# Splitting expert weights outside the expert loop: a ring of five weight groups instead of four

**Trace summary.** The page is one execution under the profiler, slowest core; times in us unless marked ns, Lnnn a source line. Parts: engine busy times, 40 slices in busy tenths (PEclk is TensorE's granted clock), DMA queues, the critical chain, the costliest instruction groups (busy, mean ns, idle before and its releaser), DMA issues.

```text
span 257.9 us, 3244 instructions; the slowest of 8 cores (256.6 to 257.9 us)
## 1 busy us (share of the span) xinstructions
PE 211.4 (82%) x1104; PEld 115.9 (45%) x1104; DVE 220.1 (85%) x261; ACT 162.9 (63%) x282; POOL 157.5 (61%) x101
## 2 busy tenths in 40 slices
PE   1999959259776789889997986976977878899994
PEld 0555525025333344445553543543534444466662
DVE  2488659999999978596999999999999999984554
ACT  4415366974354804698875847857767676698980
POOL 1010000236676510102899999999999999999970
PEclk9998999856999999999999999999999999999999
DMA  6996910053425271200021440440342200000000
GB/s 151 288 323 244 286 39 0 4 119 59 91 63 84 74 311 50 113 4 0 0 95 70 163 145 22 163 163 18 147 163 79 85 4 0 0 0 3 0 0 29
DMA packets 6945, 23.54 MB, mean 91 GB/s; under 512 B 1026, under 2 KB 4370, under 8 KB 4882
## 3 DMA queue, kind: packets, MB, share of 16 engines
q1 hardware_dynamic: 6930, 23.35, 28.6%
HBM read 23.13 MB, written 0.21 MB: 91 GB/s over the span
## 4 chain that ended last, share of the span: by engine, by line
issue 36%; PE 26%; POOL 13%; DVE 11%; ACT 9%; DMA 4%; POOLq 0%; DVEq 0%
PE pair L389 9%; POOL m_lo L370 7%; POOL hc L353 5%; ACT m L702 3%; PE ysum L556 3%; DMA cs<-c_rows 2%; PE ysum L552 2%; PE ysum L553 2%; DVE hs L897 2%; DVE m L991 2%; PE pair L526 2%; PE pair L527 1%; PE pair L533 1%; DMA tw<-tok_w_dram 1%; PE pair L424 1%
## 5 line engine op out<-in xcount | busy, mean ns | idle before, releaser
L370 POOL TENSOR_TENSOR m_lo<-m,m_hi 128x742 f16<-128x742 f32 x61 | 128.5, 2141 | 18.8 <-DVE m_hi L994 16.8
L708 ACT CAST m_hi<-m 128x742 f16<-128x742 f32 x61 | 48.9, 811 | 31.3 <-DVE m L991 31.3
L991 DVE TENSOR_TENSOR m<-m,pair 128x742 f32<-128x742 f32 x64 | 56.5, 917 | 12.3 <-ACT m L702 12.3
L702 ACT ACTIVATE m<-pair,cols 128x371 f32<-128x371 f32 x126 | 64.6, 573 | 3.5 <-PE pair L533 3.2
L258 DVE SCALAR_TENSOR_TENSOR w_split<-stage,w_split 128x2048 f16<-128x2048 f32 x16 | 49.3, 3084 | 0.4 <-ACT w_split L249 0.2
L526 PE MATMUL pair<-x_hi,w_split 128*128 128x371 f16 x126 | 40.1, 321 | 4.4 <-ACT m L702 4.4
L556 PE MATMUL ysum<-m_lo,w_split 128*128 128x371 f16 x128 | 31.0, 324 | 13.1 <-POOL m_lo L370 12.3
L553 PE MATMUL ysum<-m_hi,w_split 128*128 128x371 f16 x128 | 40.9, 320 | 0.0
L552 PE MATMUL ysum<-m_hi,w_split 128*128 128x371 f16 x128 | 40.8, 322 | 0.0
L527 PE MATMUL pair<-x_hi,w_split 128*128 128x371 f16 x126 | 40.0, 321 | 0.0
L533 PE MATMUL pair<-x_lo,w_split 128*128 128x371 f16 x126 | 30.2, 321 | 0.1
(11 more groups left out here) (200 smaller groups left out, 241.1 us busy)
## 6 DMA issues: line engine op xcount, KB each, us to landing
stage<-w_dram SPq DMA_DIRECT2D x16, 1024.0 KB, 6.0
cs<-c_rows SPq DMA_DIRECT2D x16, 185.5 KB, 3.9
x_all<-x_dram SPq DMA_DIRECT2D x8, 187.5 KB, 6.2
mats<-mats_dram SPq DMA_DIRECT2D x1, 688.0 KB, 9.0
tap_rows<-conv_rows_dram SPq DMA_DIRECT2D x1, 384.0 KB
tw<-tok_w_dram SPq DMA_DIRECT2D x1, 320.0 KB, 3.6
sel<-sel_dram SPq DMA_DIRECT2D x1, 256.0 KB, 9.5
out_dram<-sq SPq DMA_DIRECT2D x1, 185.5 KB, 2.4
```

Of the source, the lines that this page charges most:

```text
L370: pool.tensor_tensor(m_lo[n % SPLIT_BUFS][:], m[n % BUFS][:], m_hi[n % SPLIT_BUFS][:], ALU.subtract).then_inc(signal["m_lo_made"], 1)
L702: act.activation(m[n % BUFS][:, h, :], up_banks(n)[h][:, 0:T], ACT.Gelu, scale=-1 / (XSCALE * WSCALE), bias=col["b1"][:, k:k + 1]).then_in ...
L708: act.copy(m_hi[n % SPLIT_BUFS][:], m[n % BUFS][:]).then_inc(signal["m_hi_made"], 1)
L991: dve.tensor_tensor(m[n % BUFS][:], m[n % BUFS][:], halves_of(spread_bank[1 - grp % 2][:, 0:T]), ALU.mult).then_inc(signal["m_made"], 1)
```

**Timings so far.**

| what | before |
|---|---|
| median time | 260.06 us |
| profiled execution: time, span of its slowest core | 260.43 us, 257.9 us |
| the stretch from 128 to 160 us: PE, DVE, ACT, POOL busy | 27.06, 32.00, 21.84, 31.70 us |
| the stretch from 222 to 247 us: PE, DVE, ACT, POOL busy | 23.81, 16.76, 21.52, 24.86 us |
| granted TensorE clock from 128 us to 222 us | 1.00 |
| the scan's exponentials (dA, ScalarE, 32 of them) | 17.2 us busy, 16.0 us idle before them, behind DVE hs |
| waits for m_lo from 128 to 222 us: PE, PEld | 11.1, 19.3 us |
| first and last of the loop's downward matmuls | 124.3 us, 254.1 us |

**Reference program.**

```python
def _tdnn(x, W, b, gamma, beta):                      # part 1, over all 8 sequences
    K = W.reshape(OUT_DIM, CONTEXT, IN_DIM).transpose(1, 2, 0)
    y = conv(x, K, VALID) + b
    mean, var = moments of y over axes (0, 1)
    return relu((y - mean) * (gamma * rsqrt(var + EPS)) + beta)

def _L0_attn_ref(x, ...):                             # part 2, a selective scan with 16 states
    x_in, z = split(einsum('bld,ed->ble', x, in_proj_w))
    xc = silu(depthwise_conv3(x_in) + conv_b)
    delta, B_mat, C_mat = split(einsum('bli,ei->ble', xc, x_proj_w))
    delta = softplus(delta @ dt_w.T + dt_b)
    dA = exp(delta[..., None] * A)
    x_c = (delta * xc)[..., None] * B_mat[:, :, None, :]
    h = scan over l:  h[l] = dA[l] * h[l-1] + x_c[l]
    y = einsum('blis,bls->bli', h, C_mat) + xc * D_param
    y = layernorm(y * silu(z)) * ln_g + ln_b
    return einsum('bli,di->bld', y, out_w)

def _L0_ffn_ref(x, ...):                              # part 3, 64 experts, hidden 256, the best 42
    top_w, top_idx = top_k(softmax(x @ router_w + router_b), 42)
    comb = scatter(softmax(top_w))                    # tokens x experts, zero where not chosen
    h = gelu(einsum('td,edh->teh', x, w1) + b1)
    y = einsum('teh,ehd->ted', h, w2) + b2
    return einsum('ted,te->td', y, comb)

h = _tdnn(x)                                          # x: (8, 375, 128) float32
h = h + _L0_attn_ref(layernorm(h))
h = h + _L0_ffn_ref(layernorm(h))                     # (8, 371, 128)
```

**Modification.** The ring has five slots. Parts 4 to 9 are now loaded and split mostly before the loop. For parts 4 and 5, ScalarE scales the staged data in place and casts the high half (two operations a part, before states 4 and 8 of the scan), and GpSimd subtracts in eight pieces of 256 columns each, behind its product hc of states 3 to 14. The high halves of parts 6, 7 and 8 are made by ScalarE at state 11, after the scan and after the second root. Their low halves are made by VectorE in quarter-part slices, in the norm chain and ahead of the loop's first step, where it also makes the high half of part 9. Thirteen split operations stay in the loop on VectorE: the low half of part 9 after step 6, and both halves of parts 10 to 15, three or four steps apart, after steps 16 to 51. Parts 5, 6 and 7 are loaded earlier, part 7 among the scan's loads of rows of C. The scratch tiles of the softplus share space with the scan's tiles, and each split has a counter for each engine.

```diff
-W_RING = 4
+W_RING = 5
...
-EARLY_PARTS = 5
+HIGHS = {"act": [0, 1, 2, 4, 5, 6, 7, 8], "dve": [3, *range(9, 16)]}
+LOWS = {"dve": [0, 1, 2, 3, *range(6, 16)], "pool": [4, 5]}
+SCALED_PARTS = [4, 5]
+LOW_PIECES = 8
+PIECES_AT = {3: 1, 4: 1, 5: 2, 6: 1, 7: 2, 8: 1, 9: 1, 10: 2, 11: 2, 12: 1, 13: 1, 14: 1}
+LOOP_SPLITS = {6: ("low", 9), **{at: (what, p) for p, first, second in (
+    (10, 16, 19), (11, 23, 26), (12, 29, 32), (13, 35, 38), (14, 41, 44), (15, 47, 51))
+    for at, what in ((first, "high"), (second, "low"))}}
...
+                pos, e_abs, chain = hs
+                quad = hc
...
+        def staged(eng, p):
+            eng.wait_ge(stage_in[p % STAGES], 16 * (p // STAGES + 1))
+            after(eng, signal["down_done"], PAIRS * (p // 2 - W_RING + 1))
...
+        def split_low(dve, p, first=0, end=4):
+            at = slice(GROUP_COLS // 4 * first, GROUP_COLS // 4 * end)
+            hi_ready(dve, p)
+            last = dve.scalar_tensor_tensor(out=lo_part(p)[:, at], in0=stage[p % STAGES][:, at], scalar=WSCALE, in1=hi_part(p)[:, at],
+                                            op0=ALU.mult, op1=ALU.subtract)
+            if end == 4:
+                last.then_inc(signal["w_lo_dve"], 1)
+
+        def scaled_high(act, p):
+            staged(act, p)
+            act.activation(stage[p % STAGES][:], stage[p % STAGES][:], ACT.Copy, scale=WSCALE).then_inc(signal["scaled_made"], 1)
+            act.wait_ge(signal["scaled_made"], SCALED_PARTS.index(p) + 1)
+            act.copy(hi_part(p), stage[p % STAGES][:]).then_inc(signal["w_hi_act"], 1)
+
+        def scaled_low(pool, p, piece):
+            width = GROUP_COLS // LOW_PIECES
+            at = slice(width * piece, width * (piece + 1))
+            if piece == 0:
+                hi_ready(pool, p)
+            last = pool.tensor_tensor(lo_part(p)[:, at], stage[p % STAGES][:, at], hi_part(p)[:, at], ALU.subtract)
+            if piece == LOW_PIECES - 1:
+                last.then_inc(signal["w_lo_pool"], 1)
...
             def load(p):
-                after(sp, signal["w_lo_made"], p - STAGES + 1)
+                if p >= STAGES:
+                    lo_ready(sp, p - STAGES)
...
-            ahead = min(EARLY_PARTS, PARTS)
-            for p in range(ahead):
+            for p in range(7):
                 load(p)
...
             for n in range(STATES):
+                if n == 13:
+                    load(7)
                 after(sp, signal["weighed"], n - CS + 1)
                 sp.dma_start(cs[n % CS][:], c_rows[n:n + 1, :].broadcast_to([P, T])).then_inc(c_in[n % CS], 16)
-            for p in range(ahead, PARTS):
+            for p in range(8, PARTS):
                 load(p)
...
+            pieces = iter([(p, i) for p in LOWS["pool"] for i in range(LOW_PIECES)])
             for n in range(STATES - 1):
...
+                for _ in range(PIECES_AT.get(n, 0)):
+                    scaled_low(pool, *next(pieces))
...
             for n in range(STATES):
+                if n in (4, 8):
+                    scaled_high(act, SCALED_PARTS[n // 8])
+                if n == 11:
+                    split_high(act, 6)
...
-            for p in range(4, EARLY_PARTS):
-                split_high(act, p)
+            split_high(act, 7)
...
             root(var2_bank[:, 0:T], 2)
+            split_high(act, 8)
             act.wait_ge(signal["cen3_made"], 1)
...
+            split_low(dve, 6, 0, 2)
             dve.wait_ge(signal["mean2_done"], 1)
...
-            split_low(dve, 4)
+            split_low(dve, 6, 2, 4)
+            split_low(dve, 7, 0, 3)
             dve.wait_ge(signal["proj_c_done"], 1)
...
             dve.tensor_tensor(addend, root2, proj_bank[:, 0:T], ALU.mult).then_inc(signal["addend_made"], 1)
+            split_low(dve, 7, 3, 4)
+            split_low(dve, 8, 0, 2)
...
-            todo = [(split, p) for p in range(EARLY_PARTS, PARTS) for split in (split_high, split_low)]
...
+            split_low(dve, 8, 2, 4)
+            split_high(dve, 9)
             for n in range(STEPS):
...
-                elif n % 2 == 1:
-                    for split, p in todo[:1]:
-                        split(dve, p)
-                    todo = todo[1:]
+                if n in LOOP_SPLITS:
+                    what, p = LOOP_SPLITS[n]
+                    (split_high if what == "high" else split_low)(dve, p)
```

More of the change, by code:

```diff
@@ L124, in build @@
         shift = [sb(f"shift{i}", [P, 1]) for i in range(len(FACTORS))]
[L125 to L129, removed]
         out_sum, out_mean = sb("out_sum", [P, HALVES]), sb("out_mean", [P, HALVES])
         out_bias = sb("out_bias", [P, 1])
+        dt_cols = sb("dt_cols", [P, HALVES])
         a_capped, a_exp, a_neg = (sb(n, [P, HALVES * STATES]) for n in ("a_capped", "a_exp", "a_neg"))
@@ L139, in build @@
                 "veps", "bn_log", "bn_r0", "gamma_half", "bn_step", "bn_root", "gain", "mean"))))
-        y0, y_cen, h1, h1_bias = (sb(n, [P, T]) for n in ("y0", "y_cen", "h1", "h1_bias"))
+        y0 = sb("y0", [P, T])
         h2 = y0
@@ L156, in phase @@
             return lambda name, shape, dt=F32: scope.enter_context(nc.sbuf_tensor(name, shape, dt))
[L158 to L181, removed]
+        with ExitStack() as mixing:
+            tile = phase(mixing)
+            in_hi, in_lo = (tile(n, [P, MIX_TAPS, INNER], F16) for n in ("in_hi", "in_lo"))
+            z_T = tile("z_T", [P, INNER])
+            diag_d = tile("diag_d", [P, HALVES, P])
+            out_g, out_c, out_cc = (tile(n, [P, HALVES, DIM]) for n in ("out_g", "out_c", "out_cc"))
+            y_cen, h1, h1_bias = (tile(n, [P, T]) for n in ("y_cen", "h1", "h1_bias"))
+            with ExitStack() as scope:
+                tile = phase(scope)
+                x_all = tile("x_all", [P, SEQS, FRAMES])
+                xt_hi, xt_lo = tile("xt_hi", [P, SEQS, FRAMES], F16), tile("xt_lo", [P, SEQS, FRAMES], F16)
+                tw = tile("tw", [P, TAPS * DIM])
+                tap_rows = tile("tap_rows", [P, MIX_TAPS * INNER])
+                in_T = tile("in_T", [P, MIX_TAPS, INNER])
+                tw_hi, tw_lo = tile("tw_hi", [P, TAPS * DIM], F16), tile("tw_lo", [P, TAPS * DIM], F16)
+            with ExitStack() as scope:
+                tile = phase(scope)
+                xn1 = tile("xn1", [P, T])
+                xn1_hi, xn1_lo = (tile(n, [P, T + 2], F16) for n in ("xn1_hi", "xn1_lo"))
+                xc, zg, delta, dx = (tile(n, [P, HALVES, T]) for n in ("xc", "zg", "delta", "dx"))
+                bc, rest, c_sb = tile("bc", [P, T], BF16), tile("rest", [P, T]), tile("c_sb", [64, T])
+                dA = [tile(f"dA{i}", [P, HALVES, T]) for i in range(DECAYS)]
+                hs = [tile(f"hs{i}", [P, HALVES, T]) for i in range(SCANS)]
+                hc = [tile(f"hc{i}", [P, HALVES, T]) for i in range(WEIGHED)]
+                cs = [tile(f"cs{i}", [P, T]) for i in range(CS)]
+                pos, e_abs, chain = hs
+                quad = hc
+                yz, cen2, sq2 = pos, e_abs, chain
+                addend_cen, cen3 = quad[0][:, 0, :], quad[0][:, 1, :]
+                root2, addend = quad[1][:, 0, :], quad[1][:, 1, :]
@@ L221, in build @@
             "wm_made wsum_made crec_made cw_made cw_hi_made cw_lo_made comb_flipped comb_made "
-            "w_hi_made w_lo_made up_done gelu_made spread_done m_made m_hi_first m_hi_made m_lo_made m_lo_last down_done o_made").split()}
+            "scaled_made w_hi_act w_hi_dve w_lo_dve w_lo_pool up_done gelu_made spread_done m_made m_hi_first m_hi_made m_lo_made m_lo_last down_done o_made").split()}
         x_in = [kept.enter_context(nc.semaphore(f"x_in{b}")) for b in range(SEQS)]
@@ L242, in build, with hi_part, lo_part, hi_ready @@
         PARTS = 2 * GROUPS
+        def hi_part(p):
+            return w_split[p // 2 % W_RING][:, 0, p % 2, :]
+        def lo_part(p):
+            return w_split[p // 2 % W_RING][:, 1, p % 2, :]
+        def hi_ready(eng, p):
+            by = next(e for e in HIGHS if p in HIGHS[e])
+            eng.wait_ge(signal["w_hi_" + by], HIGHS[by].index(p) + 1)
+        def lo_ready(eng, p):
+            by = next(e for e in LOWS if p in LOWS[e])
+            eng.wait_ge(signal["w_lo_" + by], LOWS[by].index(p) + 1)
@@ L244, in split_high @@
+        def staged(eng, p):
+            eng.wait_ge(stage_in[p % STAGES], 16 * (p // STAGES + 1))
+            after(eng, signal["down_done"], PAIRS * (p // 2 - W_RING + 1))
         def split_high(eng, p):
-            grp, layer = divmod(p, 2)
-            eng.wait_ge(stage_in[p % STAGES], 16 * (p // STAGES + 1))
-            after(eng, signal["down_done"], PAIRS * (grp - W_RING + 1))
+            staged(eng, p)
             if eng is nc.scalar:
-                eng.activation(w_split[grp % W_RING][:, 0, layer, :], stage[p % STAGES][:], ACT.Copy, scale=WSCALE
-                               ).then_inc(signal["w_hi_made"], 1)
-            else:
```

(35 more changed lines are left out.)

**Outcome.** Change in run time: -4.7%.

The changed kernel takes 248.59 us (median of 4 runs, 248.36 to 249.19) where the kernel before takes 260.15 us: a ratio of 0.9532, 95% interval 0.9499 to 0.9566. The profiled execution took 249.19 us with a span of 246.7 us (before: 260.43 us and 257.9 us).

The account below looks back on a forecast made before the run. The prediction took GpSimd, its m_lo stretched by VectorE's splits, to pace the expert loop. Its sum was 260.1 - 12.6 + 0.5 + 0.7 = 248.7 us, given as 248.3 us, range 244.5 to 252.5 us.

Parts of the forecast that it names:

- GpSimd paces the loop, and splits stretch m_lo: In the expert loop, 128 to 222 us: GpSimd sets the pace; nine splits fewer take off about 12.6 us of stretching.
- TensorE's own work would end some 20 us earlier: In the expert loop: TensorE, at 1.90 us a step, would allow an end some 20 us earlier, which will not be reached.
- GpSimd gives back 0.5 us of idle time: In the loop's early steps without splits: GpSimd idles a little, its inputs following TensorE's 1.90 us; adds 0.5 us.
- The moved work costs 0.7 us: Before the loop: the scan holds its pace; low splits in the norm chain overshoot their holes, 0.7 us in all.
- The way to no gain: Scan and norm chain: 16 pieces of 0.56 us plus 3.6 us do not hide, 12.6 us; time 260 us (within 2%: 0.05).

**Why the prediction was right, and where it was not.**

The main cause of the gain: nine split operations fewer (a split makes one float16 half of a part of the expert weights) run on VectorE beside GpSimd's m_lo, the float16 remainder made once a step, which paced the expert loop. The 61 m_lo took 128.5 us before and 114.9 us after. With nine splits put back into the changed kernel they took 128.5 us again, and cores at full clock (a mean granted clock above 0.95) went from 243.6 to 256.9 us, the span of before. With 17 multiplications in their place, 15.7 us of VectorE in all against 20.8 us, which read one operand from PSUM, m_lo took 115.4 us and the cores 243.5 us. So it is not VectorE's time as such; that it is what the splits read and write is the author's reading, since the multiplications were shorter too.

- **GpSimd paces the loop, and splits stretch m_lo: right.** The prediction took 12.6 us for nine splits, from 1.5 us a split. Measured were 13.6 us in the profiled execution and 13.0 us at full clock; between 22 splits (128.5 us) and a single one (97.8 us) it is 1.46 us a split. Both sides take longer: an m_lo of 1.60 us alone takes up to 3.65 us, a low split 3.56 us instead of 2.28 us, a high one 2.49 us instead of 1.22 us. The splits work on SBUF alone and stretch m_lo, which reads SBUF too; the multiplications with a PSUM operand kept 0.92 us and stretched nothing (m_lo 115.4 us, against 115.5 us without them). They are also shorter than the splits (0.92 us against 1.73 and 3.04 us), but in the same trace an m_lo that VectorE makes itself, 0.93 us from 236.85 us and on SBUF alone, overlaps GpSimd's last one, which takes 1.77 us. That the place of the operands decides is still the author's reading, as no run changes it alone; nor does a run show why a high split, with one input, stretches m_lo too.
- **TensorE's own work would end some 20 us earlier: right at full clock.** The prediction gave no sum for the 20 us. With 12 of the loop's 13 splits left out, m_lo takes 97.8 us and cores at full clock need 236.4 us, 20 us less than before (256.7 us on that chip).
- **GpSimd gives back 0.5 us of idle time: the step that failed.** GpSimd's idle time behind m_hi, the float16 cast that m_lo reads, rose from between 1.7 and 1.9 us to between 3.1 and 4.0 us on the eight cores of the profiled execution. The prediction took TensorE's 1.90 us a step as fixed. With shorter m_lo TensorE was busy 32.00 of 32 us from 128 to 160 us (27.06 us before), and its granted clock, 1.00 there before, averaged 0.89; at 0.81 a step takes 2.29 us (starts of the last downward matmuls at 129.30 and 131.59 us), and GpSimd waits for its inputs. Where the clock stayed at 1.00, in the changed kernel run again, the idle time is 1.2 us. This error of 1 to 2 us and the stretching put 1.0 us too low cancel, so that it is luck that the sum, 248.7 us (given as 248.3 us without a reason), came so close to 248.59 us.
- **Only the number of splits was counted, not their places.** With the same 13 splits after every odd step from 21 to 45, as before, m_lo still takes 115.6 us, but cores at full clock need 248.6 us, 5.0 us more. Where splits follow closely, GpSimd's steps are longer than TensorE's and TensorE waits (busy 59.74 of 68 us where the wide spacing has 62.54); before and behind them TensorE limits, and GpSimd idles 5.4 us in all. TensorE's clock was also lower behind these waits (0.53 to 0.61 for 4 us in the profiled execution), and cores of equal mean clock are about 3 us apart, so that up to 2 us of the 5.0 us may be the clock's; this was not tested by itself. Taking nine splits out of the kernel before and moving nothing gave 248.0 us, so of the 12.8 us at full clock (256.4 to 243.6 us on that chip) 8.4 us need only fewer splits, and the rest, 4.4 us, come with the wider spacing. The prediction's sum had no term for the places; that it came out is luck in this respect, because the change happens to space the splits.
- **The moved work costs 0.7 us: right in sum, not in its parts.** From the first scan to the first m_lo it was 66.0 us before and is 66.4 to 66.5 us now (67.0 us on the slowest core). A piece of 256 columns took 0.67 us, not 0.56 us, but the scan's period of 2.43 us held.
- **The way to no gain**, moved work that does not hide (12.6 us), did not come: the moved work cost 0.5 us.

What stays open: whether four slots would do with the wide spacing was not tried. In the kernel before with nine splits left out VectorE waited 3.3 us once for a slot, yet it was not slower than the changed kernel with five slots and the old places (248.0 and 248.6 us).

**What to carry to other kernels.**

Where two engines stretch each other, price an operation by what it adds to the pacing engine beside it (here 1.46 us a split), and see whether an operand in PSUM takes it out of the way (17 multiplications with one left m_lo at 115.4 us). Then spread what must stay over the whole loop: the same 13 operations cost 5 us more when every second step had one, since the pacing engine idles where another one limits (5.4 us behind m_hi against 1.2 us). And once the pacing engine is relieved, read the granted clock of the next one: here TensorE became busy throughout, and cores near a clock of 0.87 took 251.9 us without 12 more splits, against 252.8 us with them (and with multiplications that had cost other cores nothing).

**What the runs showed of the hardware that was not expected.**

TensorE's granted clock in the changed kernel (core 1 of the profiled execution) fell to 0.81 from 128 to 141 us, after the engine had been busy for 9.85 of 10 us, and came back to 1.00 from 141 to 153 us, while it was busy for 12.00 of 12 us. In the profiled execution of the changed kernel with 17 multiplications added on VectorE, cores 2, 3, 6 and 7 had a mean clock of 0.85 to 0.87 and cores 0, 1, 4 and 5 one of 0.97 to 0.98, with spans of 252.4 to 254.7 us and 241.5 to 244.9 us. These were two cores of each die (cores 0 to 3 and 4 to 7). What makes the clock fall, and on which cores, no run shows.
